# Half of each turned piece of adj is issued from GpSimd's queue

### What is the reference?

```python
def gnn(x, adj, W):                      # x is layernorm(x): 8192 x 128, float32
    A_hat = adj + eye(N)
    d = sum(A_hat, axis=1) ** (-0.5)
    return relu((d[:, None] * A_hat * d[None, :]) @ (x @ W.T))

def ffn(x, ...):                         # 8 heads of 64, 64 slices
    fx, xm = x @ W_fx.T + b_fx, x @ W_x.T + b_x
    sw = softmax((xm @ W_slice.T + b_slice) / temp)       # 8192 x 8 x 64
    st = einsum(fx, sw) / (sw.sum(2) + 1e-5)
    ot = hydra(st)                                        # a small mixer on 64 tokens
    return einsum(ot, sw) @ out_w.T + out_b

x = x + gnn(layernorm(x), adj, gnn_W)
x = x + ffn(layernorm(x), ...)
```

### Which lines change?

The transfers of groups 2 and 3 of every turned piece leave SyncE's queue for GpSimd's. They count on semaphores of their own (`g_in`), and ScalarE and VectorE wait for both halves. GpSimd issues those of the first reading and of the first two units of the second right after its setup, and the rest two units ahead, before the slice steps of each unit, with the same waits for the slot as SyncE has. SyncE's order of groups becomes 0, 1. Bytes, packets and slots stay as they were.

```diff
     def piece(self, slots, at, kind, K, h, r, J, m):
         slot = at % slots
-        self.count[slot] = self.count.get(slot, 0) + (64 if kind == "C" else 16)
+        self.count[slot] = self.count.get(slot, 0) + (32 if kind == "C" else 16)
+        self.upper[slot] = self.upper.get(slot, 0) + (32 if kind == "C" else 0)
...
+        g_in = [sem(f"g_in{i}") for i in range(SLOTS)]
...
                 else:
-                    for a in (0, 2, 1, 3):
+                    for a in (0, 1):
                         c0 = p.J * BK + a * WC
...
             def row_sums(p):
                 act.wait_ge(a_in[p.slot], p.landed)
+                if p.kind == "C":
+                    act.wait_ge(g_in[p.slot], p.upper)
...
             def take(p):
                 dve.wait_ge(a_in[p.slot], p.landed)
+                if p.kind == "C":
+                    dve.wait_ge(g_in[p.slot], p.upper)
...
                 for p in pieces:
                     dve.wait_ge(a_in[p.slot], p.landed)
+                    dve.wait_ge(g_in[p.slot], p.upper)
                     turn(p)
...
         @block.gpsimd
         def _(pool):
+            def load_upper(p):
+
+                if p.prev is not None:
+                    pool.wait_ge(piece_v, p.prev + 1)
+                    if p.prev < n1:
+                        pool.wait_ge(piece_a, p.prev + 1)
+                r0 = p.K * BK + p.h * HB + p.r * PR
+                for a in (2, 3):
+                    c0 = p.J * BK + a * WC
+                    src = adj[r0:r0 + PR, c0:c0 + WC].rearrange("(u q) c -> q u c", q=Q)
+                    pool.dma_start(raw[Q * a:Q * (a + 1), p.slot, :].rearrange("q (u c) -> q u c", c=WC), src)\
+                        .then_inc(g_in[p.slot], 16)
+
...
+            for row in first_plan:
+                for u, pieces in row:
+                    if u:
+                        for p in pieces:
+                            load_upper(p)
+            for _, _, pieces in second_plan[:2]:
+                for p in pieces:
+                    load_upper(p)
...
                         if f == 0:
                             pool.memset(sw_sum, 0.0).then_inc(zero_done, 1)
+                if i + 2 < U2:
+                    for p in second_plan[i + 2][2]:
+                        load_upper(p)
                 if i >= 2:
                     for k in tile_steps[i - 2]:
                         slice_step(k)
```

More of the change, by code:

```diff
@@ L38 @@
 DECAY_MIN = -1.0e4
-Piece = namedtuple("Piece", "n slot prev landed kind K h r J m")
+Piece = namedtuple("Piece", "n slot prev landed upper kind K h r J m")
 Unit = namedtuple("Unit", "m K h J first last bank")
@@ L69, in __init__ @@
     def __init__(self):
-        self.n, self.held, self.count = 0, {}, {}
+        self.n, self.held, self.count, self.upper = 0, {}, {}, {}
     def piece(self, slots, at, kind, K, h, r, J, m):
         slot = at % slots
-        self.count[slot] = self.count.get(slot, 0) + (64 if kind == "C" else 16)
-        p = Piece(self.n, slot, self.held.get(slot), self.count[slot], kind, K, h, r, J, m)
+        self.count[slot] = self.count.get(slot, 0) + (32 if kind == "C" else 16)
+        self.upper[slot] = self.upper.get(slot, 0) + (32 if kind == "C" else 0)
+        p = Piece(self.n, slot, self.held.get(slot), self.count[slot], self.upper[slot], kind, K, h, r, J, m)
         self.held[slot] = self.n
```

### What did one profiled run look like?

How to read it: one execution, slowest core, us unless ns; L and a number is a source line. 1 busy time by engine, 2 the same in 40 slices (tenths; PEclk the granted TensorE clock), 3 DMA queues, 4 the chain that set the end, 5 groups by cost and what they waited for, 6 DMA issues and landing times.

```text
span 1801.6 us, 13606 instructions
## 1 busy us (share of the span) xinstructions
PE 1234.5 (69%) x3074; PEld 579.5 (32%) x3074; DVE 1195.4 (66%) x1603; ACT 659.4 (37%) x2833; POOL 220.8 (12%) x242
## 2 busy tenths in 40 slices
PE   1032254256566657658769767989898989897788
PEld 1010021122223223223324323444444444443444
DVE  5475654654565675677668767787878787776644
ACT  3444343343344444444444430233333333334211
POOL 1000000000000000000000000133333333334212
PEclk9996576677778878879889989999999999999679
DMA  9999999989999999999999999999999999997546
GB/s 323 385 298 361 294 295 263 241 255 241 250 229 241 226 249 240 231 241 231 233 234 237 235 232 223 204 251 250 256 243 252 247 253 248 254 233 164 117 99 158
DMA packets 371504, 437.60 MB, mean 243 GB/s; under 512 B 22728, under 2 KB 335176, under 8 KB 371424
## 3 DMA queue, kind: packets, MB, share of 16 engines
q1 hardware_dynamic: 365408, 417.85, 96.0%
q0 software_dynamic: 6016, 18.90, 3.3%
HBM read 415.69 MB, written 20.97 MB: 242 GB/s over the span
## 4 chain that ended last, share of the span: by engine, by line
PE 36%; DMA 28%; SPq 18%; DVE 14%; issue 4%; POOL 0%; ACT 0%; DVEq 0%; POOLq 0%; ACTq 0%
DMA raw<-in_adj 25%; PE acc L529 25%; SPq L456 16%; DVE turned L835 4%; PE acc L714 3%; PE bank_ab L606 2%; DVE part_n L841 2%; DMA x_in<-in_L_ffn_hy_out_w 1%; DVE part_c L853 1%; SPq L451 1%; DVE mx L1007 1%; PE bank_c L598 1%; DVE raw L1003 1%; PE bank_c L600 1%; PE bank_c L599 1%
## 5 line engine op out<-in xcount | busy, mean ns | idle before, releaser
L529 PE MATMUL acc<-turned,sup 128*128 128x512 f32 x2048 | 976.6, 635 | 181.4 <-DVE turned L835 120.8
L835 DVE STREAM_TRANSPOSE turned<-raw 128x2048 f32<-128x2048 f32 x256 | 583.7, 2297 | 158.3 <-PE acc L529 158.3
L529 PEld LDWEIGHTS acc<-turned,sup 128*128 128x128 f32 x2048 | 415.3, 205 | 719.5 <-issue 512.0
L737 ACT ACTIVATE bank_ab<-raw 128x256 f32<-128x256 f32 x576 | 213.9, 371 | 362.1 <-DMA raw<-in_adj 275.7
L853 DVE TENSOR_REDUCE part_c<-raw 128x3 f32<-128x768 f32 x144 | 136.6, 948 | 144.0 <-DMA raw<-in_adj 142.8
L841 DVE TENSOR_REDUCE part_n<-raw 128x1 f32<-128x1024 f32 x112 | 134.7, 1214 | 146.7 <-DMA raw<-in_adj 146.6
L731 ACT ACTIVATE bank_ab<-raw 128x1024 f32<-128x1024 f32 x112 | 114.9, 1026 | 206.5 <-DMA raw<-in_adj 206.1
L791 ACT ACTIVATE raw<-raw,neg_mx 128x64 f32<-128x64 f32 x512 | 170.1, 337 | 2.6 <-POOL raw L1258 2.5
L784 ACT ACTIVATE xnT<-bank_ab 128x128 fp32r<-128x128 f32 x64 | 17.7, 277 | 410.8 <-PE bank_c L600 361.5
L1244 POOL TENSOR_TENSOR rstd<-mvx,half 128x4 f32<-128x4 f32 x16 | 16.4, 1026 | 1215.3 <-DVE mvx L990 1215.3
L563 PE MATMUL bank_d<-total,same_q 128*128 128x32 f32 x16 | 5.1, 409 | 162.7 <-DVE total L889 162.7
(11 more groups left out here) (208 smaller groups left out, 852.8 us busy)
## 6 DMA issues: line engine op xcount, KB each, us to landing
raw<-in_adj SPq DMA_DIRECT2D x1024, 256.0 KB, 8.2
raw<-in_adj SPq DMA_DIRECT2D x112, 1024.0 KB, 15.0
raw<-sw_dram SPq DMA_DIRECT2D x64, 256.0 KB, 7.1
sw_dram<-raw POOLq DMA_DIRECT2D x56, 256.0 KB, 7.8
sup<-in_x SPq DMA_DIRECT2D x32, 128.0 KB, 4.9
x_in<-in_x SPq DMA_DIRECT2D x16, 256.0 KB, 10.5
out_x<-raw POOLq DMA_DIRECT2D x16, 256.0 KB, 5.0
x_in<-in_L_ffn_hy_in_w SPq DMA_DIRECT2D x9, 256.0 KB, 10.3
```

The source lines that it names most:

```text
L529: ins = pe.matmul(acc[b][:, :], sup[:, u.J * NW + w, :], turned[:, u.m % 2, w, :], start=(u.first and w == 0), stop=(u.last and w == NW - ...
L737: ins = act.activation(junk_of(u), raw[:, p.slot, u * WC:(u + 1) * WC], ACT.Copy, accum_out=part_c[:, p.K % 2, UP * (2 * p.h + p.r) + u, p ...
L835: dve.transpose(turned[:, p.m % 2, :, p.r * PR:(p.r + 1) * PR].rearrange("p w (u q) -> p u w q", q=Q), raw[:, p.slot, :].rearrange("p (u w ...
```

### What were the times without the change?

| | |
|---|---|
| time, median of 3 runs | 1799.27 us (1799.19 to 1800.72) |
| the profiled execution: its time, its span | 1803.56 us, 1801.6 us |
| busy: PE, DVE, ACT, POOL | 1234.5, 1195.4, 659.4, 220.8 us |
| bytes moved by DMA | 437.60 MB, mean 243 GB/s |
| queue of SyncE, share of the 16 engines' span | 96.0% |
| queue of GpSimd, share | 3.3% |
| chain that ended last: DMA, PE, SyncE issuing, DVE | 28%, 36%, 18%, 14% |

### What happened to the run time?

Slower: a run takes 4.4% more time than it did.

The changed kernel takes 1879.98 us (median of 4 runs, 1863.64 to 1890.64), beside 1799.23 us before: a ratio of 1.0438, 95% interval 1.04 to 1.0477, so about 81 us slower. The profiled execution took 1881.84 us, its span is 1880.0 us.

A forecast was written before the change was run, and what follows sets the result against it. The prediction took the adj stream, capped by bytes entering one 32-partition group at a time, to bind until PE does; gains of 45 + 30 + 5 = 80 us off 1799.23 us gave 1720 us, range 1620 to 1815.

The forecast's parts named there:

- my 330 GB/s: Turned pieces of the adj stream: predicted to rise from 236 to about 330 GB/s, freeing 180 us of transfer.
- The step that failed: Turned adj pieces: bytes entering one 32-partition group at a time set the cap; two queues fill two groups together.
- The rates that I had read: First 45 us shown: straight pieces about 410 GB/s, turned about 232; later sw reload, half-length packets, mostly 210 to 240.
- my mechanism: Turned pieces: two queues let groups 0 or 1 and 2 or 3 fill together, giving about 330 GB/s.
- The sum: Gain of 45 + 30 us in the first reading and 5 us in the second, 80 us in all.
- GpSimd's price: GpSimd's issue of a 256 KB transfer: estimated 1.2 us, 2.4 us a piece, about 3 us between second-reading slice steps.
- The adverse case I named: Engines alternate queues without filling groups at once, or GpSimd issues upper halves late: about 1830 us; slower given 0.18.

### Why was the prediction wrong?

I forecast 1720 us (1620 to 1815) and a gain; the kernel took 1880 us. The main cause of the loss is the order of the transfers: the change gave each queue one half of the partitions (groups 0 and 1 on SyncE's, 2 and 3 on GpSimd's), and transfers that follow each other into one half, with nothing going into the other, run slower than transfers that alternate between the halves.

- **The cause, by undoing it and by doing it alone.** With both queues kept but each queue alternating (0, 2 and 1, 3) the kernel took 1808 us, 72 us less than the change. With one queue and only the order changed from 0, 2, 1, 3 to 0, 1, 2, 3 the kernel before went from 1799 to 1869 us. Another alternating order on one queue, 0, 3, 1, 2, took 1799 us.
- **Where.** 66 of the 78 us between the two traces were lost in the first reading, and alternation brought back all of them (it ended at 1065.9 us, before at 1068.0). In the second reading 12 us were lost, and with alternation 9 still were. There the mean rate from 1200 to 1600 us was 242 GB/s with one half to each queue and 243 with alternation: with both queues at work it hardly mattered which half each one held. So the loss seems to come where one queue's half is filled alone, at 204 GB/s; how much of the first reading ran like that was not measured.
- **How much, in the rate.** In stretches near 100 us where only transfers of turned pieces are on their way, the rate was 232 to 233 GB/s with every step to the other half, 219 with half of the steps staying in the same half, and 204 with groups 0 and 1 alone. From 600 to 1000 us it was 236 before, 225 with the order 0, 1, 2, 3, and 214 in the change.
- **A page that bears on it.** The Trainium skill, "SBUF — State Buffer", section "Door 1: The DMA port swizzle", says that partitions 0 to 63 reach only 8 of 16 ports, the same 8 as partitions 0 to 31 alone. It gives about 218 GB/s as the limit of one half and about 436 for all 16; the 204 of groups 0 and 1 alone and the 410 of transfers over 128 partitions agree in kind. That the ports themselves were the limit isn't shown by any run here. Of transfers into both halves at once the same page says, in the section "Can I just issue two DMAs to hit both halves?", that two of them, one at partition 0 and one at partition 64, measured only 6% over a single one. By that my 330 GB/s was not to be had; here alternation had 232 where one half alone had 204, 14% more.
- **The step that failed: "the cap goes with the bytes that enter one 32-partition group at a time", so that two queues let groups 0 or 1 and 2 or 3 fill together.** The rates that I had read stand: 410 against 232 GB/s, and about the same for packets half as long. But if the single group of 32 partitions were the unit, the order of the groups in one queue would be worth nothing, and 0, 1, 2, 3 cost 70 us. What counts is the half of 64 partitions, and one queue that alternates between the halves had already what two queues give. I took turned pieces to rise to 330 GB/s. With the two queues at opposite halves (0, 2 and 3, 1), the arrangement meant to suit my mechanism best, 600 to 1000 us ran at 234 GB/s and the kernel took 1816 us. The old order of the groups stood in the diff, and I never asked what it was worth: 70 us.
- **The sum.** I counted 45 + 30 us of gain in the first reading and 5 in the second. The traces show a loss of 66 us in the first and 12 in the second.
- **GpSimd's price was overestimated.** I put one issue at 1.2 us, since it has twice the packets; it took 587 ns, as good as the 581 ns of the store of the slice weights; GpSimd's queue counts 80 packets for either. All 512 came to 299.4 us, and the first reading hid its share wholly, since with alternating halves it ended as early as before. Whether the issues between the slice steps are what the second reading lost isn't shown.
- **The adverse case I named** was 1830 us, from queues served in turn without filling at once, or from late upper halves. That two queues bring no gain was right, but with alternating halves the two queues cost only 9 us (0, 2 and 1, 3) or 16 us (0, 2 and 3, 1) against the kernel before. In the first reading the upper halves were not late but early: they overtook straight pieces, and ScalarE's wait for those rose from 206 to 317 us. Holding them back brought this wait to 119 us, raised that for turned pieces from 250 to 405 us, and gave some 15 us in all; once the halves alternate it gives nothing measurable.
- **Sharing between the queues.** The landing of SyncE's transfers into 32 partitions went from 8.2 to 14.2 us after issue, GpSimd's came after 9.1, and the mean rate over the span fell. The Trainium skill, "DMA: Bandwidth & Descriptors", section "Queues, rings and completion order", says that each engine takes turns between the queues that have work; the trace agrees with it in that GpSimd's transfers passed straight pieces queued before them.

What stays open: why alternating transfers stop at 232 GB/s when transfers over all 128 partitions reach 410. Those differ in two things, the number of partitions and the length of their rows (4 KB against 1 KB), and no run parts them. Open too is what the last 9 us (ratio 1.0048, interval 1.0026 to 1.0071) of the two-queue form consist of. They lie in the second reading, and two waits have grown with it: with alternating halves VectorE's turns waited 10.8 us for transfers, before not at all, and ScalarE's exponentials 14.5 us for GpSimd's scaling, before 2.5 us. No run takes one of them away.

### What carries over to other kernels?

When transfers go into part of the partitions, ask which half, 0 to 63 or 64 to 127, each one fills, and keep neighbours in every queue in different halves; here that order was worth 70 us of 1799. A queue for each half does as well only as long as both queues have work at the same time. Before transfers are split over two queues, look at whether the engines are already busy all the time. Here they were: the second queue added no rate of itself, but changed the order in which they worked, and that order is what the split really changed. A busy share near 1 doesn't tell a fast stretch from a slow one: it read 1.03 at 214 GB/s and 1.06 at 236.

### What did the hardware show that I had not expected?

- The order of four transfers of 256 KB into 32 partitions each, in one queue, sets their rate: 232 GB/s for 0, 2, 1, 3, 233 for 0, 3, 1, 2, and 219 for 0, 1, 2, 3.
- A transfer of 256 KB into 32 partitions counts as 272 packets on SyncE's queue (139,264 fewer packets there for 512 transfers moved) but as 80 on GpSimd's (40,960 more for the same 512). So packets of the two queues can't be compared, and the count fell though the bytes did not.
- An issue on GpSimd took 587 ns for a load of 1 KB rows into 32 partitions and 581 ns for a store of 2 KB rows from 128 partitions: its time didn't grow with the number of rows, 256 against 128.
